# Issuing the next sequence's row maxima ahead of the stack loads on the sync engine's queue

## What was changed

In step t, SP's first-half maxima of sequence t+1 move from behind the first-half stack loads of sequence t+2 to directly behind the scratch stores and the weight load. They then stand ahead of SP's waits for the landed scratch parts and for the middle of step t's main product. No transfer is added or taken away.

```diff
                     sp_out(sp, t + 2, 0, p)
                     sp_out(sp, t + 2, 1, p)
                     sp_weights(sp, t + 2)
+                if live(t + 1):
+                    sp_maxima(sp, t + 1, q, 0)
+                if live(t + 2):
                     sp.wait_ge(S.q_out, (t + 2) * 48 + 48)
                     sp.wait_ge(S.k_out, (t + 2) * 48 + 48)
                     if live(t):
                         sp.wait_ge(S.main_ps, t * U + U // 2)
                     sp_half(sp, t + 2, 0, p)
-                if live(t + 1):
-                    sp_maxima(sp, t + 1, q, 0)
```

## The program it belongs to

```python
q, k, v = (x @ w).reshape(B, S, 16, 16)   # for wq, wk, wv; x is layer-normed
q, k = apply_rope(q), apply_rope(k)
scores = einsum('bqhd,bkhd->bhqk', q, k) / math.sqrt(16) + causal
out = einsum('bhqk,bkhd->bqhd', softmax(scores), v).reshape(B, S, 256) @ wo
```

## Baseline

| what | value |
|---|---|
| median of three runs | 1210.86 us |
| profiled execution, its own time | 1210.06 us |
| its span | 1208.2 us |
| TensorE busy over the span | 986.7 us (82%) |
| VectorE, ScalarE, GpSimd busy | 676.5, 492.7, 411.3 us |
| TensorE busy in one step, 221.60 to 241.80 us | 19.64 of 20.20 us, granted clock 1.00 |
| VectorE, ScalarE, GpSimd busy in that step | 16.48, 11.88, 9.73 us |
| DMA share in that step | 0.64 |
| SP waiting for the split maxima (L825), whole span | 44.2 us, 17 times |
| TensorE's weight load waiting for the maxima's transfers, 60 to 380 us | 0.2 us, once |
| TensorE waiting for a K stack load (L283), 60 to 380 us | 0.5 us, once |

### Profiler output for the unedited kernel

How to read it: one execution, slowest core, us unless ns; L and a number is a source line. 1 busy time by engine, 2 the same in 40 slices (tenths; PEclk the granted TensorE clock), 3 DMA queues, 4 the chain that set the end, 5 groups by cost and what they waited for, 6 DMA issues and landing times.

```text
span 1208.2 us, 22961 instructions
## 1 busy us (share of the span) xinstructions
PE 986.7 (82%) x7572; PEld 826.4 (68%) x7572; DVE 676.5 (56%) x1656; ACT 492.7 (41%) x1063; POOL 411.3 (34%) x540
## 2 busy tenths in 40 slices
PE   4799999999989999999997788786751369979920
PEld 3577777777767888888887667565651368868820
DVE  4578888888754544444433467657843135446633
ACT  2255656565564333333322345343310135535510
POOL 5345454545333100000001556324274710034145
PEclk7799999999999999999998679895555679989975
DMA  7766666666622700000000566501022333346534
GB/s 239 164 185 154 180 157 179 156 177 158 181 47 72 286 1 1 1 0 0 1 1 9 134 150 140 123 2 31 1 91 89 120 101 115 118 135 201 172 110 130
DMA packets 110751, 130.30 MB, mean 108 GB/s; under 512 B 12007, under 2 KB 101869, under 8 KB 110573
## 3 DMA queue, kind: packets, MB, share of 16 engines
q1 hardware_dynamic: 93292, 102.22, 31.3%
q0 software_dynamic: 6144, 16.79, 4.5%
q10 hardware_dynamic: 11232, 10.23, 2.5%
HBM read 64.04 MB, written 64.49 MB: 106 GB/s over the span
## 4 chain that ended last, share of the span: by engine, by line
PE 60%; DVE 12%; issue 7%; another core or an unknown queue 6%; POOL 5%; DMA 4%; ACT 4%; SPq 2%; POOLq 0%; ACTq 0%; DVEq 0%
PE bank L1561 5%; PE bank L1562 5%; PE bank L1563 5%; PE bank L1989 4%; PE bank L344 3%; PE bank L240 3%; PE bank L291 3%; DVE a_negm L637 3%; PE bank L241 2%; PE bank L242 2%; PE bank L1622 2%; PE bank L1624 2%; PE bank L1625 2%; PE bank L1991 2%
## 5 line engine op out<-in xcount | busy, mean ns | idle before, releaser
L637 DVE TENSOR_REDUCE a_negm<-bank 128x2 f32<-128x512 f32 (+1 forms) x192 | 123.0, 682 | 18.5 <-PE bank L291 17.8
L509 ACT ACTIVATE a_prob<-bank 128x512 f32<-128x512 f32 x192 | 104.2, 595 | 64.3 <-PE bank L323 64.2
L2069 POOL DMA_INDIRECT m_yg<-sorted_out,m_rows x64 | 60.5, 946 | 168.1 <-DMA sorted_out<-m_y 120.9
L1561 PE MATMUL bank<-f_xF_hi,wff_hi 128*128 128x512 f32 x256 | 102.6, 401 | 0.9 <-DVE f_hf L1584 0.9
L1563 PE MATMUL bank<-f_xF_hi,wff_lo 128*128 128x512 f32 x256 | 101.3, 396 | 0.0
L1562 PE MATMUL bank<-f_xF_lo,wff_hi 128*128 128x512 f32 x256 | 101.2, 395 | 0.0
L1584 DVE TENSOR_TENSOR f_hf<-bank,f_sg 128x512 f32<-128x512 f32 x64 | 44.2, 691 | 96.5 <-PE bank L1563 76.3
L2007 DVE TENSOR_TENSOR m_h<-bank,m_sg 128x176 f32<-128x176 f32 (+1 forms) x156 | 35.5, 270 | 109.2 <-ACT m_sg L1998 75.1
L757 POOL TENSOR_SCALAR_AFFINE_SELECT a_prob<-a_prob 128x1024 f32<-128x1024 f32 x64 | 68.4, 1093 | 43.6 <-ACT a_prob L509 43.2
L1576 ACT CAST f_h_hi<-f_hf 128x512 fp32r<-128x512 f32 x64 | 39.7, 620 | 95.1 <-DVE f_hf L1584 95.1
L1937 POOL DMA_INDIRECT sorted_in<-m_xn,m_rows x64 | 62.1, 971 | 30.9 <-issue 19.1
(11 more groups left out here) (247 smaller groups left out, 2988.8 us busy)
## 6 DMA issues: line engine op xcount, KB each, us to landing
scr<-a_split SPq DMA_DIRECT2D x96, 256.0 KB, 2.5
a_Q<-scr SPq DMA_DIRECT2D x64, 192.0 KB, 3.5
a_K<-scr SPq DMA_DIRECT2D x64, 192.0 KB, 4.4
m_xt<-sorted_in SPq DMA_DIRECT2D x78, 128.0 KB
sorted_out<-m_y ACTq DMA_DIRECT2D x78, 128.0 KB
sorted_in<-f_zeros SPq DMA_DIRECT2D x12, 768.0 KB, 8.5
pair<-b_split SPq DMA_DIRECT2D x16, 256.0 KB, 3.1
out<-x_res SPq DMA_DIRECT2D x32, 128.0 KB
```

What stands on the lines that cost most here:

```text
L509: nc.scalar.activation(o, src, ACT.Exp, scale=float(HD) ** -0.5).then_inc(S.exps, 1)
L637: nc.vector.tensor_reduce(R.negm[:, p, j, heads[0]:heads[0] + n], ps[bank][:, :].rearrange("p (h k) -> p h k", h=n), axis=AX.X, op=ALU.max ...
L1561: pe.matmul(o[:, :], wh, xh, start=(c == 0), stop=False)
```

## Expected

The prediction took TensorE to set the pace of the first attention layer, with late first-half loads making it wait. Fourteen steps at about 1.0 us add 14 us to 1211 us, giving 1225 us, range 1214 to 1234.

## Measured

Slower: a run takes 4.2% more time than it did.

The changed kernel takes 1262.69 us (median of 9 runs, 1257.03 to 1267.04) against 1210.5 us for the kernel before on the same chips (10 runs): a ratio of 1.0421, 95% interval 1.0395 to 1.0446. It is 52 us slower. The forecast was slower too, but by 14 us.

The account below looks back on a forecast made before the run.

Parts of the forecast that it names:

- Nothing gained by earlier maxima: First attention layer, 60 to 380 us: TensorE hardly waits for maxima transfers, 0.2 us once, so nobody stands behind them.
- The loads start about 3.7 us later: SP's queue, each step: first-half stack loads go out from about 233.5 us instead of 229.78, 3.7 us later.
- A K load lands 4.0 us after issue, so 0.8 to 1.3 us of wait is left: Next step's first rows pair: last load lands at 238.8 to 239.3 us, using up about 2.6 us of slack.
- the forecast's last issue at 234.8 us: SP's queue: early end of the 234.8 to 235.3 us in which the last first-half K load was expected to issue.
- Part of the wait is given back by idle time TensorE already had: TensorE idles about 0.5 us a step, mostly for VectorE's maxima, which would then be ahead; part of the wait returns.
- Fourteen steps at 1.0 us make 14 us: First attention layer: about 1.0 us of new TensorE wait in each of fourteen steps, 14 us in all.
- The range, 1214 to 1234 us: Whole kernel: predicted span around 1225 us, with chances 0.03 of faster, 0.10 of within 0.3%, 0.87 of slower.

## Review

### Why the direction was right and the size wrong

The main cause: the four small transfers of the maxima take SP 2.45 us to issue, and since the change they stand ahead of the first-half stack loads, which TensorE needs to start its next step, while the maxima themselves were hardly ever waited for. Each step TensorE now waits 2.0 us for a K load (28.6 us over 14 waits, 0.5 us before), and after nine of these waits it works for some microseconds at the lower of its two clock levels, which costs 17 us in sum. Together they are 45 of the 46.2 us by which the first attention layer grew. With SP standing still for the maxima at the same place, but issuing them behind the loads, the kernel took 1211.78 us, no slower than before; with two of the four ahead 1230.98 us; with all four 1262.69 us.

The forecast was 14 us slower and the kernel became 52 us slower. Of the 38 us between, about 14 are the wait in each step, put at 1.0 us where it measured 2.0, and 17 are the clock, put at nothing. Some 6 us lie behind the layer, in code that the change does not touch, and stay open.

- **Nothing gained by earlier maxima: right.** TensorE had waited 0.2 us for them in the whole layer, and earlier maxima gave nothing back.
- **The loads start about 3.7 us later: nearly right.** Counted from the weight load ahead of them they start 4.0 us later (2.52 us became 6.54). Missing was the time SP takes to pass its three remaining waits behind the maxima, 0.27 us (the maxima's issue ends at 239.03, the loads start at 239.30).
- **A K load lands 4.0 us after issue, so 0.8 to 1.3 us of wait is left: too small.** The 4.0 us were the median of the two K loads of one step, the quickest step of the layer, and stood in for the last of the two, the one TensorE waits for. Over the 14 steps of the kernel before that median is 4.4 us in the middle, and 4.4 to 4.5 in the changed kernel. In the changed kernel's step read closely the last K load took 4.72 us, and 0.13 us more passed until TensorE moved. With these 0.85 us and the 0.27 us of the step above, the 0.84 us of wait that follow from the forecast's last issue at 234.8 us (234.8 + 4.0 against the 237.96 at which TensorE wanted the loads) become 1.96; measured, TensorE restarted 2.04 us later. The second-half loads, which now follow directly, are not what stretched it: with them moved away the last K load still took 4.93 us and the kernel 1257.93 us.
- **Part of the wait is given back by idle time TensorE already had: wrong.** Its waits for VectorE's maxima are 6.5 us in 23 waits before and after. By the order of the program they come later in the step, behind pairs that VectorE can only begin when TensorE has restarted; that this is why a stall ahead of the step saves nothing there is argued and not tested.
- **Fourteen steps at 1.0 us make 14 us: the sum lacked the clock.** The forecast took a wait to cost its own length. Filled with extra matmuls of no use, the same late loads cost 16 us less (1246.48 us): the granted clock stayed at 1.00 in every 40 us window from 100 to 380 us, where the changed kernel fell to 0.91 to 0.96 in five of them. The Trainium skill, "TensorE: Matmul & The Clock Gate", section Terms, puts the penalty at the throttled time times what is missing of the clock. The trace agrees: 17 us by that sum in the windows, against the 16 us by which keeping TensorE busy shortened the run.
- **The range, 1214 to 1234 us, was too narrow on its slow side.** The wait was what two times of several microseconds left over, so 0.1 us of error in either counts 1.4 us over fourteen steps, and the clock had no place in the range at all.

What stays open is why some waits were followed by a stretch at the lower clock level and others not: one of 1.56 us was, one of 1.88 us was not.

### What to carry to other kernels

On a queue that issues in program order, the price of moving a transfer forward is its issue time, paid by everything it overtakes: add up the issues (four of 4 KB took 2.45 us here), not the bytes, and compare them with the slack of the first overtaken transfer that an engine waits for. Work out that slack from the latest landing over all steps, not from one step's median. Where TensorE has no other work in a new wait, count the clock as well: here 28 us of waits cost 45.

### What the runs showed of the hardware beyond expectation

With the maxima issued first, TensorE's granted clock went to its lower level around nine of the 14 waits for a K load, idle gaps of 1.56 to 3.35 us; at the other five, of 1.41 to 1.88 us, it stayed at 1.00, so the length of the gap alone does not decide. In one step the engine had been idle 1.77 us by the row, the clock stayed at 1.00 for at least another 1.5 us of work and then was at 0.50 for 248 to 250 us. Eight matmuls whose result nobody reads, 128x512 each, kept it at 1.00 from 100 to 380 us and made the kernel 16 us faster. The 4 KB transfers cost SP more issue time each (573 ns in the middle of 128) than the 192 KB loads (443 ns in the middle of the 64 K loads). And with the second-half loads moved away, a K load was seen to land at least 0.87 us after the DMA engines had last carried anything.
